# The second pair of row tiles in plain products, and a new order of the first loads

## The edit

Pair 1 is summed in the plain way too: eight products that use B11, B21, B12 and B22 as pair 0 does. The subtractions that make T1 to T4 and their splits move: T1 and T3 are summed after pair 0's routing, T2 and T4 and all the splits stand in pair 1's `first()`. The sums and additions that the Strassen-Winograd way needs begin with pair 2, so their semaphores count from `p - 1`. In pair 0 the loads and the work are reordered: A21 comes after the first piece of R, B11 after the second piece, and TensorE multiplies two pieces of R for both tiles, then B11 for both tiles, then the other two pieces of R. The diff, cut to its core (the counts in `step` that go from `p` to `p - 1` are left out, and the waits of that kind):

```diff
# SyncE: the first loads
             load_raw(0, A11)
             load_r(0)
+            load_raw(0, A21)
             load_r(1)
+            load_w("B11")
             load_raw(0, A12)
+            load_raw(0, A22)
             load_r(2)
             load_r(3)
-            load_raw(0, A21)
-            load_raw(0, A22)
-            load_w("B11")
             load_w("B21")
# SyncE: load of A12
+                if first:
+                    sp.wait_ge(s_a_lo[A12], 2)
+                elif not last:
+                    sp.wait_ge(s_s_lo[4], p - 1)
                 if not last:
-                    sp.wait_ge(s_s_lo[4], p)
                     load_raw(p + 1, A12)
# GpSimd
-            for j in (A11, A12, A21, A22):
+            for j in (A11, A21, A12, A22):
...
-            sum_s3(1, True)
-            sum_s1(1, True)
-            sum_s2(1, True)
             a_rest(1, A11)
             a_rest(1, A12)
-            sum_s4(1)
-            pool.wait_ge(s_mixed[0][Q], 1)
-            fetch_mix(1, 0)
-            s_rest(1, 2, s2[:], s2_hi, s2_lo)
-            s_rest(1, 1, s1[:], s1_hi, s1_lo)
-            s_rest(1, 3, s3[:], s3_hi, s3_lo)
+            a_rest(1, A21)
+            a_rest(1, A22)
 
...
             def first():
+                pool.wait_ge(s_mixed[0][Q], 1)
+                fetch_mix(1, 0)
                 pool.wait_ge(s_mixed[1][R], 1)
                 fetch_mix(1, 1)
-                a_rest(1, A21)
-                a_rest(1, A22)
-                s_rest(1, 4, raw[A12][:], s2_hi, s2_lo)
-                prepare(2)
+                sum_s3(2, True)
+                sum_s1(2, True)
+                a_rest(2, A11)
+                a_rest(2, A12)
+                sum_s2(2, True)
+                sum_s4(2)
+                s_rest(2, 3, s3[:], s3_hi, s3_lo)
+                s_rest(2, 2, s2[:], s2_hi, s2_lo)
+                s_rest(2, 1, s1[:], s1_hi, s1_lo)
# ScalarE
             a_top(0, A11)
             r_top(0)
+            a_top(0, A21)
             r_top(1)
+            for h in range(2):
+                w_top("B11", B11, T1, h)
             a_top(0, A12)
+            a_top(0, A22)
             r_top(2)
             r_top(3)
-            a_top(0, A21)
-            a_top(0, A22)
+            for h in range(2):
+                w_top("B21", B21, NT4, h)
             act.wait_ge(s_r_sum[0], 1)
             z_top(0, R, ps_r[:, 0:width[R]])
-            for h in range(2):
-                w_top("B11", B11, T1, h)
             act.wait_ge(s_r_sum[1], 1)
             z_top(1, R, ps_5[:, 0:width[R]])
-            for h in range(2):
-                w_top("B21", B21, NT4, h)
...
-            t_top(1, T1)
-            exps(0)
             act.wait_ge(s_b_in, 16)
             act.copy(b_hi[:], b_raw[:]).then_inc(s_b_hi, 1)
-            sum_top(1, 3, s3[:], s3_hi)
+            exps(0)
             act.wait_ge(s_q_half, 1)
             a_top(1, A11)
-            sum_top(1, 1, s1[:], s1_hi)
...
-            sum_top(1, 2, s2[:], s2_hi)
...
             def first():
-                act.wait_ge(s_p[1], 2)
-                act.copy(z_sum[1][:, cols(L)], ps_1[:, 0:NS]).then_inc(s_p1_out, 1)
-                t_top(2, T2)
-                hwt_top(1)
-                t_top(3, T3)
                 act.wait_ge(s_p[2], 2)
                 z_top(0, L, ps_1[:, 0:NS])
-                t_top(4, NT4)
+                hwt_top(1)
+                t_top(1, T1)
                 seed(1, 0, L)
+                seed(1, 0, Q)
+                seed(1, 0, R)
+                act.wait_ge(s_p[7], 2)
+                t_top(2, T2)
+                exps(2)
+                act.wait_ge(s_p[3], 2)
+                z_top(0, Q, ps_6[:, 0:NS])
+                t_top(3, T3)
                 act.wait_ge(s_r_sum[0], 2)
                 z_top(0, R, ps_r[:, 0:width[R]])
-                seed(1, 0, Q)
-                seed(1, 0, R)
-                act.wait_ge(s_p[6], 2)
-                sum_top(1, 4, raw[A12][:], s2_hi)
+                hwt_top(2)
+                t_top(4, NT4)
                 a_top(2, A11)
-                exps(2)
                 a_top(2, A12)
-                added_top(1, 1, Q)
+                act.wait_ge(s_p[5], 2)
+                z_top(1, Q, ps_5[:, 0:NS])
                 sum_top(2, 3, s3[:], s3_hi)
+                sum_top(2, 2, s2[:], s2_hi)
                 sum_top(2, 1, s1[:], s1_hi)
-                added_top(1, 1, L)
-                hwt_top(2)
-                added_top(1, 0, Q)
                 seed(1, 1, L)
-                sum_top(2, 2, s2[:], s2_hi)
-                exps(3)
+                act.wait_ge(s_p[4], 2)
+                z_top(1, L, ps_1[:, 0:NS])
+                seed(1, 1, R)
+                seed(1, 1, Q)
                 act.wait_ge(s_r_sum[1], 2)
                 z_top(1, R, ps_r[:, 0:width[R]])
-                seed(1, 1, R)
-                seed(1, 1, Q)
+                exps(3)
# VectorE
-            for j in range(4):
+            for j in range(2):
                 r_rest(j)
             for h in range(2):
                 w_rest("B11", B11, B11, T1, h)
+            for j in range(2, 4):
+                r_rest(j)
+            for h in range(2):
+                w_rest("B21", B21, B21, NT4, h)
             z_rest(0, 0, R, ps_r[:, 0:width[R]])
             z_rest(0, 1, R, ps_5[:, 0:width[R]])
-            for h in range(2):
-                w_rest("B21", B21, B21, NT4, h)
...
-            dve.wait_ge(s_w0_lo["B11"], 2)
-            t_sum(1, T1, T3, T1)
-            dve.wait_ge(s_w0_lo["B12"], 2)
-            t_sum(3, T3, T2, T3)
-            dve.wait_ge(s_expert, 1)
             rank_experts(0, 0)
-            weigh_experts(0, 0)
             dve.wait_ge(s_b_hi, 1)
             dve.tensor_tensor(b_lo[:], b_raw[:], as_f32(b_hi[:]), ALU.subtract).then_inc(s_b_lo, 1)
+            weigh_experts(0, 0)
             hwt_rest(0)
             z_rest(0, 0, Q, ps_5[:, 0:NS])
             output(0, 0, L)
             z_rest(0, 1, Q, ps_r[:, 0:NS])
             output(0, 0, R)
             output(0, 0, Q)
-            dve.wait_ge(s_t_sum[1], 1)
-            dve.wait_ge(s_t_sum[3], 1)
-            dve.wait_ge(s_w0_lo["B22"], 2)
-            t_sum(2, T2, T2, T1)
             rank_experts(0, 1)
             weigh_experts(0, 1)
-            dve.wait_ge(s_t_sum[2], 1)
-            dve.wait_ge(s_w0_lo["B21"], 2)
-            t_sum(4, NT4, NT4, T2)
+            dve.wait_ge(s_w0_lo["B11"], 2)
+            t_sum(1, T1, T3, T1)
+            dve.wait_ge(s_w0_lo["B12"], 2)
+            t_sum(3, T3, T2, T3)
...
             def first():
+                z_rest(1, 0, L, ps_1[:, 0:NS])
                 hwt_rest(1)
-                z_rest(1, 0, L, ps_1[:, 0:NS])
-                output(0, 1, L)
+                dve.wait_ge(s_t_sum[1], 1)
+                dve.wait_ge(s_t_sum[3], 1)
+                dve.wait_ge(s_w0_lo["B22"], 2)
+                t_sum(2, T2, T2, T1)
+                for c in (L, Q, R):
+                    output(0, 1, c)
+                dve.wait_ge(s_t_sum[2], 1)
+                dve.wait_ge(s_w0_lo["B21"], 2)
+                t_sum(4, NT4, NT4, T2)
+                rank_experts(1, 0)
+                weigh_experts(1, 0)
+                t_rest(1, T1)
+                z_rest(1, 0, Q, ps_6[:, 0:NS])
                 dve.wait_ge(s_t_sum[4], 1)
                 t_rest(2, T2)
-                output(0, 1, Q)
-                output(0, 1, R)
-                t_rest(1, T1)
                 z_rest(1, 0, R, ps_r[:, 0:width[R]])
+                hwt_rest(2)
                 dve.wait_ge(s_t_sum[3], 1)
                 t_rest(3, T3)
-                rank_experts(1, 0)
-                dve.wait_ge(s_p1_out, 1)
-                dve.wait_ge(s_p[6], 2)
-                add(ps_6, p1, u2).then_inc(s_u2, 1)
-                weigh_experts(1, 0)
+                z_rest(1, 1, Q, ps_5[:, 0:NS])
+                for c in (L, R, Q):
+                    output(1, 0, c)
                 t_rest(4, NT4)
-                dve.wait_ge(s_p[7], 2)
-                add(ps_6, p1, u3).then_inc(s_u3, 1)
-                dve.wait_ge(s_p[5], 2)
-                dve.wait_ge(s_u3, 1)
-                add(ps_5, u3, u3).then_inc(s_z_sum[1, Q], 1)
-                added_rest(1, 1, Q)
-                dve.wait_ge(s_p[4], 2)
-                add(ps_6, p1, p1).then_inc(s_z_sum[1, L], 1)
-                added_rest(1, 1, L)
-                hwt_rest(2)
-                dve.wait_ge(s_p[3], 2)
-                dve.wait_ge(s_u2, 1)
-                add(ps_5, u2, u2).then_inc(s_z_sum[0, Q], 1)
-                output(1, 0, L)
-                added_rest(1, 0, Q)
-                output(1, 0, R)
+                z_rest(1, 1, L, ps_1[:, 0:NS])
+                z_rest(1, 1, R, ps_r[:, 0:width[R]])
                 rank_experts(1, 1)
-                z_rest(1, 1, R, ps_r[:, 0:width[R]])
-                output(1, 0, Q)
                 weigh_experts(1, 1)
# TensorE
-            def first_r(bank, t, half):
-                pe.wait_ge(s_a_lo[2 * t + half], 1)
```

(122 more changed lines are left out.)

## What the kernel has to compute

```python
cond   = einsum('bct,bcd->bdt', x, weights[condition])     # 16 matrices 64 x 64
result = einsum('bnd,od->bno', cond, W_base) + b_base
probs  = softmax(einsum('bnd,ed->bne', cond, W_gate))
top_p, top_i = top_k(probs, 2);  top_p = top_p / sum(top_p)
route_w = sum(one_hot(top_i, 8) * top_p[..., None], axis=-2)
hw     = einsum('bnd,erd->bner', cond, A) * route_w[..., None]
out    = x + result + einsum('bner,eor->bno', hw, B)       # scaling 16 / 16
```

## Where the time went without the edit

| | before |
|---|---|
| median of 3 runs | 950.12 us (949.57 to 950.32) |
| the profiled execution's own time | 950.2 us |
| its span in the profile | 948.4 us |
| TensorE matmul busy | 936.9 us, 99% of the span |
| VectorE, ScalarE, GpSimd busy | 432.8, 383.4, 548.3 us |
| granted TensorE clock, all 40 slices | 9 tenths or more (mean 1.00) |

### One profiled run, no edit

The page is one execution under the profiler, slowest core; times in us unless marked ns, Lnnn a source line. Parts: engine busy times, 40 slices in busy tenths (PEclk is TensorE's granted clock), DMA queues, the critical chain, the costliest instruction groups (busy, mean ns, idle before and its releaser), DMA issues.

```text
span 948.4 us, 16849 instructions
## 1 busy us (share of the span) xinstructions
PE 936.9 (99%) x5462; PEld 880.4 (93%) x5462; DVE 432.8 (46%) x1333; ACT 383.4 (40%) x815; POOL 548.3 (58%) x514
## 2 busy tenths in 40 slices
PE   8989999999999999999999999999999999999998
PEld 6979999999999999999999999999999999999997
DVE  5884444443444434444434444344443344443444
ACT  6734334433434333343334343433433343433332
POOL 2885556555466555565554765555655547555560
PEclk9999999999999999999999999999999999999999
DMA  9333322233322333222333223332223332233312
GB/s 309 125 112 122 133 101 90 88 119 133 114 98 87 110 122 133 97 92 88 122 133 111 99 88 111 122 133 92 94 90 122 133 111 99 89 111 122 133 48 86
DMA packets 41452, 107.13 MB, mean 113 GB/s; under 512 B 4449, under 2 KB 8674, under 8 KB 41442
## 3 DMA queue, kind: packets, MB, share of 16 engines
q1 hardware_dynamic: 41440, 107.01, 32.4%
q10 hardware_dynamic: 2, 0.00, 0.0%
HBM read 73.43 MB, written 33.55 MB: 113 GB/s over the span
## 4 chain that ended last, share of the span: by engine, by line
PE 92%; POOL 3%; issue 1%; DMA 1%; SPq 1%; DVE 1%; POOLq 0%; ACT 0%; DVEq 0%
PE ps L801 54%; PE ps_r L801 18%; PE ps_out L819 10%; PE ps_out L829 9%; DMA w_sum<-in_w_t 1%; POOL a_lo L308 1%; PE ps_hwt L825 1%; POOL s_lo L312 1%; POOL s_sum L333 0%; POOLq L342 0%; POOL mix L346 0%; SPq L220 0%; POOL s_sum L319 0%; POOL s_sum L325 0%; SPq L224 0%
## 5 line engine op out<-in xcount | busy, mean ns | idle before, releaser
L308 POOL TENSOR_TENSOR a_lo<-raw,a_hi 128x512 fp32r<-128x512 f32 x128 | 164.9, 1310 | 239.5 <-ACT a_hi L410 239.4
L620 DVE TENSOR_TENSOR z_sum<-ps,z_sum 128x448 f32<-128x448 f32 x155 | 96.9, 625 | 242.0 <-PE ps L801 241.9
L801 PE MATMUL ps<-w_hi,s_hi 128*128 128x448 f32 x496 | 183.7, 370 | 1.5 <-DVE z_sum L620 1.1
L801 PE MATMUL ps<-w_lo,s_hi 128*128 128x448 f32 x496 | 181.2, 365 | 0.0
L801 PE MATMUL ps<-w_hi,s_lo 128*128 128x448 f32 x496 | 179.7, 362 | 0.0
L801 PE MATMUL ps_r<-r_lo,a_hi 128*128 128x264 f32 x496 | 140.9, 284 | 0.0
L801 PE MATMUL ps_r<-r_hi,a_hi 128*128 128x264 f32 x496 | 140.7, 284 | 0.0
L801 PE MATMUL ps_r<-r_hi,a_lo 128*128 128x264 f32 x496 | 140.6, 283 | 0.0
L801 PE MATMUL ps<-w_hi,a_hi 128*128 128x448 f32 x372 | 138.5, 372 | 0.0
L801 PE MATMUL ps<-w_lo,a_hi 128*128 128x448 f32 x372 | 135.2, 363 | 0.0
L801 PE MATMUL ps<-w_hi,a_lo 128*128 128x448 f32 x372 | 135.0, 363 | 0.0
(11 more groups left out here) (97 smaller groups left out, 1596.4 us busy)
## 6 DMA issues: line engine op xcount, KB each, us to landing
raw<-in_x_t SPq DMA_DIRECT2D x128, 256.0 KB, 2.7
o_sb<-in_x SPq DMA_DIRECT2D x64, 512.0 KB, 3.6
out_x<-o_sb SPq DMA_DIRECT2D x62, 512.0 KB, 2.7
w_sum<-in_w_t SPq DMA_DIRECT2D x8, 448.0 KB, 9.7
r_raw<-in_w_t SPq DMA_DIRECT2D x4, 264.0 KB, 4.4
table_raw<-in_cond_w SPq DMA_DIRECT2D x2, 256.0 KB, 9.3
b_raw<-in_b_t SPq DMA_DIRECT2D x1, 512.0 KB, 10.6
out_x<-o_sb SPq DMA_DIRECT2D x2, 224.0 KB, 2.1
```

The source lines that it names most:

```text
L308: pool.tensor_tensor(a_lo[j][:], raw[j][:], as_f32(a_hi[j][:]), ALU.subtract).then_inc(s_a_lo[j], 1)
L620: return dve.tensor_tensor(to, bank[:, 0:NS], other, ALU.add)
L801: mm = pe.matmul(bank[:, 0:w.shape[-1]], a[:, k, :], w[:, k, :], start=(opens and k == 0 and q == 0), stop=(closes and k == KH - 1 and q = ...
```

## On the chip

Change in run time: -0.22%.

The changed kernel takes 947.56 us (median of 12 runs, 946.93 to 950.46) against 950.04 us before (12 runs, 949.36 to 951.13). The ratio is 0.9978, with a 95% interval of 0.9970 to 0.9986: faster by 0.22%, or about 2.1 us (the two medians are 2.5 us apart). The profiled execution took 946.93 us, the fastest of the 12, with a span of 945.2 us.

What follows compares the result with a forecast made beforehand. TensorE, busy 99% of the span at full clock, was taken as the bound. 950.1 - 0.8 (start) - 3.5 (waits) + 0.4 (wait kept) + 2.4 (eighth product) = 948.6 us, range 947.2 to 950.3 us.

Steps and rivals of the forecast that it cites:

- the likeliest case: Whole kernel: a time within 0.2% of before, given a chance of 0.48.
- the faster one: Whole kernel: faster than before by over 0.2%, given a chance of 0.40.
- the four waits: Pair 1, 45 to 70 us: TensorE waits for VectorE 1.5, 1.1, 0.5 and 0.4 us, 3.5 us in all.
- kept 0.4 us: Pair 1: about 0.4 us of wait stays, as VectorE makes two weight sums between small operations that TensorE needs.
- The gain of the start, 0.8 us: Pair 0: of 2.6 us of waits for R the longer, 1.5 us, goes; 0.8 us is left as gain.
- The price of the eighth product, 2.43 us in full,: Pair 1: eight products in place of seven cost TensorE 2.43 us, paid in full.
- The rival: Pair 1: VectorE's weight sums and splits stay ahead, the 3.5 us of waits remain: 951.7 us; no chance of its own.

## Review

### Why the prediction was right, and which of its steps missed

The prediction was 948.6 us, within 0.2% of before as the likeliest case, in a range of 947.2 to 950.3 us. The measured 947.56 us lies in the range. The gain is 0.22%, and its interval (0.14 to 0.30%) has the bound of 0.2% inside it, so it stays open whether the likeliest case or the faster one came.

**The main cause** is that pair 1 (the second pair of row tiles), summed in the plain way, needs nothing from T1 to T4, the sums of weight blocks whose low parts VectorE splits off in that pair. With the plain pair alone, and the old start, the kernel took 947.68 us, a ratio of 0.9978 to the kernel before, which is the ratio of the whole change. With the four low parts left out of the kernel before, and nothing else changed in pair 1's seven products, it took 946.52 us (ratio 0.9961), pair 1 was 3.1 us shorter, and the waits for split weights, for the split of R (the last 264 columns) and for a sum of products were gone. The prediction had this right: it said that the waits of pair 1 are for VectorE, which is busy all the time there, and that the plain way removes them. The work itself stays: all four sums and all four splits stand inside the changed kernel's pair 1, from 39.5 to 64.1 us, with a single wait of 0.2 us for VectorE.

**A path that the prediction left out leads over GpSimd.** It put each of the four waits down to a busy VectorE and added them up. The last of them, 0.5 us for the split of the routed low-rank part, doesn't fit: VectorE had been idle for 1.5 us shortly before. The chain behind it goes back over ScalarE to GpSimd, which was busy 4.99 of the 5 us from 50 to 55 us and whose instructions took longer beside VectorE's splits (3.05 us for a subtraction that takes 1.29 without them). By that chain TensorE could go on at 67.4 us at the earliest, so taking away the earlier waits alone would have gained little. With the splits left out the same wait ended at 64.4 us, so the splits held pair 1 up by way of GpSimd too. The plain way also spares GpSimd the sums of pair 1's inputs: it was busy for 23.6 us in the changed kernel's pair 1 and for 30.2 us before. This path is read from one execution of each kernel, and how much of the gain came by it and how much by VectorE's queue stays open: no run changes one without the other.

**The size of the waits was taken too small.** The prediction added up the rows of waits, 3.5 us, kept 0.4 us, and paid 2.43 us for the eighth product: a gain of 0.7 us in pair 1. By the starts of TensorE's matmuls pair 1 went from 34.10 to 32.15 us, a gain of 1.95 us with the product paid, so about 4.4 us of lost time are gone and not 3.1. A row of waits leaves out what stands in the stretched matmul records on both sides of a stall: at one stall with a row of 0.37 us the starts lost 0.64 us.

**The gain of the start, 0.8 us, failed.** The prediction took 0.8 us of the 2.6 us that TensorE waits for pieces of R as won by the new order of loads and work in pair 0, and took later waits as unchanged. These 2.6 us were one execution's: in two other kernels that start in the old order they were 1.2 and 1.9 us. The new order alone made the kernel slower: 951.25 us, ratio 1.0013 (1.0004 to 1.0022). Two things were missed. In that kernel TensorE's first waits (0.7 and 1.1 us) are followed in some executions by half the clock, 0.50 from 9 to 12 us; with the waits filled by matmuls of zeros none of 11 runs showed it. And even then the kernel took 950.79 us, no faster than before: VectorE began its two sums of weights, 4.07 us that stand ahead of pair 0's routing, 0.66 us later, and TensorE lost 0.7 us waiting for the routed part (read from one execution of each kernel; no run takes this cause away by itself). The change moves these sums behind the routing, so there the new start does no harm; but with it or without it the plain pair's kernel had the same ratio, and whatever the start gives is below what the runs resolve.

**The price of the eighth product, 2.43 us in full,** is right as time that TensorE spends on it, but leaving a product out doesn't give it back. With one of the eight products left out the changed kernel took 948.71 us, and 946.9 us in the three runs whose clock stayed at 0.999 or more, against 947.5 us with all eight at such a clock. TensorE then waits 2.2 us at the end of pair 1 for the low part of the second tile's L, which hangs behind GpSimd's and ScalarE's sums for pair 2. In the changed kernel that low part is ready 0.16 us before TensorE comes to it.

So the total came out close (1.5 us of gain forecast, about 2.1 measured) partly by luck, as two errors were of opposite sign: 1.3 us too little in pair 1, and most or all of 0.8 us too much at the start. The rival, that the weight work would still hold TensorE up in the plain pair, didn't come.

### What to carry to other kernels

Where a fast algorithm needs prepared operands, look for the first unit of work that uses them: doing that one unit in the plain way can cost less than waiting for the preparation. Size a stall by the distance of the matmuls' starts on both sides of it, against the distance in undisturbed rows, and not by the row of waits. Before adding stalls up, look at the last one and follow the chain behind it: the engine that the row names is only its last link, and a stall ahead of it may be worth nothing as long as the chain stays. An earlier start is worth something only if the engine that feeds the next step also gets earlier; check what stands ahead of that step in the other engines' order, and whether the new waits fall where TensorE's clock can drop.

### What the runs showed of the hardware

**VectorE and GpSimd take turns.** In the kernel before, three of VectorE's splits of the weight sums took 2.36, 3.08 and 2.75 us while GpSimd worked beside them; in the changed kernel the first two, with GpSimd idle, took 2.02 us each. GpSimd was held up as well: a copy into `mix` took 2.08 us. GpSimd's timeline before, and then with the four splits left out:

```profile
47.38 2.08 POOL L346 CAST mix<-table 64x128 fp32r x1
...
50.01 4.31 POOL L308 TENSOR_TENSOR a_lo<-raw,a_hi 128x512 fp32r<-128x512 f32 x2
54.28 3.05 POOL L312 TENSOR_TENSOR s_lo<-raw,s_hi 128x512 fp32r<-128x512 f32 x1
```

```profile
47.55 0.29 POOL L346 CAST mix<-table 64x128 fp32r x1
...
48.40 2.55 POOL L308 TENSOR_TENSOR a_lo<-raw,a_hi 128x512 fp32r<-128x512 f32 x2
52.37 1.29 POOL L312 TENSOR_TENSOR s_lo<-raw,s_hi 128x512 fp32r<-128x512 f32 x1 [1.43 <-ACT s_hi L414]
```

Without the splits the same three take 0.29, 2.55 and 1.29 us: each of the three was 1.8 us longer beside the splits, a little less than one split takes alone. The Trainium skill, "SBUF — State Buffer", section "Who interferes with whom", says that a VectorE instruction with two inputs in SBUF and a GpSimd instruction that reads SBUF exclude each other over a shared port; the trace agrees, with 0.29 us against 2.08.

**A short wait can cost TensorE half its clock.** With the new start alone, after waits of 0.7 and 1.1 us, the granted clock was 0.50 for about 3 us, 1.2 GHz in place of 2.4, and matmuls of R started 0.22 us apart in place of 0.12 from 8.6 to 11.9 us, about 1.5 us lost. With the plain pair one product short the same followed on one wait of 2.2 us. The length of the wait alone doesn't decide it: in the profiled execution of the kernel before, TensorE waited 1.1 and 1.5 us in the same stretch and the clock stayed at 1.00. The Trainium skill, "TensorE: Matmul & The Clock Gate", section "What's actually happening", knows the same two levels and says that the engine's recent activity sets them; the trace agrees on the levels, with 0.50 and 1.00 as its only steady values. The drop doesn't come in every execution: a mean clock of 0.998 or less was seen in 4 of 11 runs of the new start alone, 3 of 12 of the whole change, none of the 18 of these two with the first waits filled, and none of the 9 with the old start and the plain pair.
